# Bodies of their own for expert units of at most 128 rows in a fused FFN and mixture-of-experts kernel

**Profiler page.** How to read it: one execution, slowest core, us unless ns; L and a number is a source line. 1 busy time by engine, 2 the same in 40 slices (tenths; PEclk the granted TensorE clock), 3 DMA queues, 4 the chain that set the end, 5 groups by cost and what they waited for, 6 DMA issues and landing times.

```text
span 393.7 us, 11143 instructions
## 1 busy us (share of the span) xinstructions
PE 358.8 (91%) x2894; PEld 352.0 (89%) x2895; DVE 231.6 (59%) x670; ACT 245.1 (62%) x525; POOL 105.0 (27%) x92
## 2 busy tenths in 40 slices
PE   7799999999998899599999969999987999999960
PEld 7799999999987789599999959999987999999960
DVE  2354566657767956345455776557687555776430
ACT  3344466666764528457667886778788666887510
POOL 2000012343325502032123054121351333304251
PEclk9957999999999999989999998999999999999996
DMA  6940742122885559332133568137487433303042
GB/s 156 235 122 2 253 177 70 55 83 82 281 246 163 194 159 270 75 68 47 21 70 70 187 125 258 20 68 251 64 261 241 67 68 68 57 11 40 5 52 25
DMA packets 33885, 46.89 MB, mean 119 GB/s; under 512 B 3106, under 2 KB 29858, under 8 KB 33698
## 3 DMA queue, kind: packets, MB, share of 16 engines
q1 hardware_dynamic: 25568, 36.46, 30.4%
q0 software_dynamic: 7584, 9.85, 15.5%
q10 hardware_dynamic: 706, 0.24, 0.5%
HBM read 33.05 MB, written 15.59 MB: 124 GB/s over the span
## 4 chain that ended last, share of the span: by engine, by line
PE 72%; DMA 7%; issue 6%; ACT 4%; POOL 3%; SPq 3%; ACTq 2%; DVE 2%; POOLq 0%; DVEq 0%
PE hps L626 23%; PE yps L634 20%; PE yps L515 12%; PE hps L504 11%; PE xps L524 3%; DMA raw<-in_L_ffn_W 2%; DMA xu<-in_x_turned 2%; ACT g L888 2%; POOL expert_rows L454 2%; DMA expert_rows<-rows,idx 1%; PE rL L544 1%; PE yps L573 1%; POOL out_rows L485 1%; DMA xu<-expert_rows 1%; SPq L287 1%
## 5 line engine op out<-in xcount | busy, mean ns | idle before, releaser
L626 PE MATMUL hps<-xT,w1s 128*128 (+1 forms) x816 | 136.3, 303 | 12.3 <-ACT g L888 4.9
L962 DVE TENSOR_TENSOR hT<-g,hT 128x256 fp32r<-128x256 f32 (+1 forms) x200 | 89.6, 450 | 96.3 <-ACT hT L891 65.5
L634 PE MATMUL yps<-w2s,hT 128*128 (+1 forms) x888 | 129.2, 285 | 1.8 <-DVE hT L962 1.8
L626 PEld LDWEIGHTS hps<-xT,w1s 128*128 128x128 f32 x816 | 116.4, 190 | 15.5 <-issue 13.2
L634 PEld LDWEIGHTS yps<-w2s,hT 128*128 128x128 f32 x888 | 117.8, 191 | 2.2 <-DVE hT L962 2.1
L469 POOL DMA_INDIRECT out_rows<-ysb,yidx x39 | 64.2, 1647 | 176.6 <-DVE ysb L1291 170.9
L888 ACT ACTIVATE g<-hps,biasT 128x256 f32<-128x256 f32 (+1 forms) x128 | 64.6, 505 | 52.5 <-PE hps L626 50.1
L504 PE MATMUL hps<-xT,fc1T 128*128 128x256 f32 x384 | 58.4, 292 | 3.5 <-ACT g L782 1.5
L891 ACT ACTIVATE hT<-g 128x256 fp32r<-128x256 f32 (+1 forms) x128 | 57.8, 452 | 4.1
L454 POOL DMA_INDIRECT expert_rows<-rows,idx x32 | 33.3, 1042 | 98.8 <-DVE fillpos L1027 91.5
L515 PE MATMUL yps<-fc2T,hT 128*128 (+1 forms) x384 | 56.6, 289 | 1.0 <-DVE rows L985 1.0
(11 more groups left out here) (161 smaller groups left out, 223.1 us busy)
## 6 DMA issues: line engine op xcount, KB each, us to landing
raw<-in_L_ffn_W SPq DMA_DIRECT2D x16, 1024.0 KB, 7.1
xu<-expert_rows SPq DMA_DIRECT2D x16, 397.5 KB
expert_rows<-fill SPq DMA_DIRECT2D x8, 397.5 KB, 4.8
xu<-in_x_turned SPq DMA_DIRECT2D x8, 256.0 KB
raw<-in_fc_turned SPq DMA_DIRECT2D x4, 256.0 KB, 8.2
b2bc<-in_L_ffn_b SPq DMA_DIRECT2D x1, 1024.0 KB, 11.7
raw<-in_fc_turned SPq DMA_DIRECT2D x1, 768.0 KB, 12.7
out_rows<-ysb,yidx POOLq DMA_INDIRECT x39
```

Of the source, the lines that this page charges most:

```text
L626: mm = nc.tensor.matmul(hps[:, c % 2, 0:n_rows], w1s[:, a, k, c * P:(c + 1) * P], xT[:, bass.ds(v % 2, 1), b, k, 0:n_rows], start=(n == 0) ...
L634: mm = nc.tensor.matmul(yps[:, j, 0:D], hT[:, a, c, j * P:(j + 1) * P], w2s[:, bass.ds(slot, 1), b, c, :], start=(c == 0 and n == 0), stop ...
L962: nc.vector.tensor_tensor(hT[:, 1, c, 0:n_rows], g[:, c, 0:n_rows], hT[:, 0, c, 0:n_rows].bitcast(F32), ALU.subtract).then_inc(hsplit_done, 1)
```

**Timings so far.**

| what | value |
|---|---|
| time, median of 3 runs | 390.87 us (390.33 to 395.96) |
| the profiled execution's own time | 395.37 us |
| its span in the trace | 393.7 us |
| TensorE (PE) busy | 358.8 us, 91% of the span |
| ScalarE (ACT) busy | 245.1 us, 62% |
| VectorE (DVE) busy | 231.6 us, 59% |
| chain that ended last | PE 72%, DMA 7%, issue 6%, ACT 4% |
| first product of the experts (L626) | 816 matmuls, 136.3 us |
| gelu of the experts (L888) | 128 instructions, 64.6 us |
| granted TensorE clock, mean | 0.965 |

**Computes.**

```python
# x: (2, 1024, 256); cond: gelu(x @ fc1^T + fc1_b) @ [fc2 | expert of the batch]^T + bias
xt = cond(x, itok, ...).reshape(2048, 256)
S = sigmoid(xt @ Wg)                                   # (2048, 8)
G, I = top_k(S, 2)
h = gelu(einsum('nd,edf->enf', xt, W1) + b1[:, None])  # tanh form
y = einsum('enf,efd->end', h, W2) + b2[:, None]
combine = zeros((2048, 8)).at[arange(2048)[:, None], I].add(G)
return x + einsum('ne,end->nd', combine, y).reshape(x.shape)
```

**Patch.** Units of one tile take a third path. On TensorE the chunks 3 to 7 of their first product have 128 columns instead of 256 (chunks 0 to 2, in `open_unit`, and the last unit of all stay as they were). On ScalarE and VectorE the body for a unit exists a third time, with 128 columns in gelu, high half and low half; the branch that picks it lies inside the Else of the one before.

```diff
@@ expert_unit on TensorE @@
                 for c in range(BACK, C):
-                    unit_first(NV + i, c, e, WIDE if n_tiles == JW else UNIT)
+                    unit_first(NV + i, c, e, (P, UNIT, WIDE)[n_tiles - 1])
@@ ScalarE @@
                 with act.If(tiles_of > J):
                     expert_hidden(i, e, expert, opened, closed, WIDE)
                 with act.Else():
-                    expert_hidden(i, e, expert, opened, closed, UNIT)
+                    with act.If(tiles_of > 1):
+                        expert_hidden(i, e, expert, opened, closed, UNIT)
+                    with act.Else():
+                        expert_hidden(i, e, expert, opened, closed, P)
@@ VectorE @@
                 with dve.If(this.tiles > J):
                     expert_lows(i, e, opened, closed, WIDE, before)
                 with dve.Else():
-                    expert_lows(i, e, opened, closed, UNIT, before)
+                    with dve.If(this.tiles > 1):
+                        expert_lows(i, e, opened, closed, UNIT, before)
+                    with dve.Else():
+                        expert_lows(i, e, opened, closed, P, before)
```

**After the run.** The edit cost 23.0% of the run time.

| | before | with the change |
|---|---|---|
| time, median | 393.41 us (4 runs, 390.33 to 399.31) | 484.16 us (4 runs, 479.32 to 485.55) |
| ratio, 95% interval | | 1.2305 (1.223 to 1.238) |
| span of the profiled execution | 393.7 us | 477.5 us |
| TensorE busy | 358.8 us | 383.1 us |
| mean granted TensorE clock | 0.965 | 0.894 |

The change makes the kernel 23% slower. The median of the kernel before is that of the three executions known ahead of the prediction and one more, of 399.31 us. From the page of after: busy times; the granted clock in 40 slices; q14, one of two queues by which engines get their instructions (packets, MB, share; the other, q8, had 15 packets before and after); the shares of the chain that ended last; the two products of the experts (busy, mean ns, then idle time before them and its releaser).

The account below looks back on a forecast made before the run. TensorE is full elsewhere, but ScalarE sets the pace in the two thin units: 1.1 us saved in each, 2.2 us in all, mostly taken back for DMA and branches, about 0.7 us net, giving 390.2 us, range 388.5 to 392.6.

Parts of the forecast that it names:

- the change acts on few units: Timeline: only two units, 256 wide on ScalarE with a single tile, are affected; about 28.5 us together.
- two more branch levels cost a little: Branches picking the body: a small cost without its own figure, part of what cuts 2.2 us to 0.7 us net.
- The sizes of single narrow instructions on ScalarE: ScalarE's gelu and high half: 128 columns less take off 112 and 108 ns, 0.22 us per chunk.
- a deduction for transfers: Next unit's rows and weights by DMA, 0.70 busy: thin units partly wait; with branches, takes back most of 2.2 us.
- The way to the other side: TensorE's 128-column fp32r products at twice 0.12 us add 3.65 us per unit, ending near 395 us; no separate chance given.

Follow-up runs that it names:

- experiment 6: Kernel before with 60 never-run instructions in VectorE's loop (302 instructions) and 45 more ahead of it, so it begins 48 later: 398.91 us, one execution.

**Why the prediction was wrong.**

The main cause of the measured outcome is the code of VectorE's loop over units. A third body made it about 356 instructions long instead of 238, and at the place where it stood it no longer stayed loaded: VectorE stood still at each of the 15 jumps back to the loop's head (2.52 to 6.15 us) and, in units of at most 256 rows, at the jump over a body (2.02 us in one of them). Fourteen such stalls sum to 106.3 us in the trace. A third body of unchanged width alone, in the kernel before, took 483.81 us; the change without VectorE's part took 393.13 us; the change with 100 instructions that never run ahead of VectorE's loop took 397.56 us, against 484.16 us without them.

- The step that failed was the first one, "the change acts on few units". It holds for the arithmetic: two units of 17 have one tile. It does not hold for the code. The loop is one piece of program, and every unit goes through it, so that each turn paid, thin or not: of the 106.3 us, the two thin units had 14.47 and 14.56, the others the rest.
- It failed again as a term: the forecast put the code at "two more branch levels cost a little". That term, put at next to nothing without a row for it, was some 91 us (393.41 to 484.16).
- The sizes of single narrow instructions on ScalarE were right. A gelu went from 469 to 356 ns and a high half from 418 to 311 ns (by 113 and 107; 112 and 108 were forecast). What came of it per thin unit was 0.71 and 0.76 us, read in the change without VectorE's part, where 1.1 us was forecast before a deduction for transfers. In the time of that kernel (ratio to before 0.9987, interval 0.9939 to 1.0034) it can't be told from nothing.
- The way to the other side that the forecast named, a narrow fp32r product slower than a wide one, was not it: six products of 128 columns took 0.62 us from start to start, six of 256 columns 0.73.
- How some 4 to 15 us per unit on an engine that is 59% busy become 23%: behind the stall VectorE makes two low halves and then empties `yps`, for which TensorE's second product waits (63.2 us in 14 waits). TensorE had 59.5 us more idle time in the span, and behind the longest gaps it ran at a lower clock (0.50 for nearly 7 us after one of 12.29 us), which by the estimate above makes up nearly all of the other 24.3 us: 67.9 us of its busy time were at a granted clock of 0.50, where it had been 20.5.

The stalls go with code that comes in: VectorE stood still for 3.16 and 2.02 us behind two taken branches, with three packets, 0.02 MB, on the instruction queue q14 in the same stretch. The loop of 356 instructions stalled at one place and not 103 instructions later (484.16 and 397.56 us). The kernel before, with its loop lengthened to 302 instructions by some that never run, stayed loaded at two places 48 apart (392.97 and 398.91 us, one execution each). How much code stays loaded, and why the place counts, these runs do not show.

Could the profile of before have told it? It had the row: 12 packets on the instruction queue q14, and none between 179 us and the end of the span, for a loop that turned a dozen times in that stretch. That is a loop that stays loaded, and it was to grow from about 238 to 356 instructions, by half its length, which was a reason to ask whether it still would. What it could not have told is whether this place would be a good one for the longer loop.

**What to carry to other kernels.**

A specialised body inside a loop can be paid for by every turn of the loop, also by those that never enter the body: here 14 stalls of 106.3 us in all, 29.03 us of them (14.47 and 14.56) in the two units that used the new body. Before adding one, count the instructions of the loop on each engine (about 238 and 302 stayed loaded on VectorE in the places tried, 356 in one of two), and after it look at the instruction queue's packets and at idle time put down to issue behind a loop's jump: a handful of packets that stop after the first turns was good here (12 to 16 in all), a few in each turn (89 in all) went with a stall in each. For the loop of 356 instructions its place in the program mattered as well: an edit ahead of it took the loss away (484.16 to 397.56 us), and by the same token another might bring one, which no run showed (the 48 instructions of experiment 6 did not). I would rather shorten the loop (about 192 instructions, 399.83 us) than count on a lucky place; that is a judgement, since no run moved that loop.

**What the runs showed of the hardware that was not expected.**

- Behind taken branches, with packets on q14 in the same stretch (3 in 6.33 us), VectorE stood still for 2.02 and 3.16 us in the unit shown, for up to 6.15 us at one jump, and with three such jumps for up to 14.6 us before one instruction.
- A block of 100 instructions that are never run made a kernel faster by 86.6 us (484.16 to 397.56), by nothing but where it put the loop behind it.
- ScalarE's loop of about 312 instructions with three bodies, in the same program as VectorE's loop of about 238, showed no such stalls: 14 packets on q14 in the whole execution, 12 before, and no idle time of ScalarE put down to issue longer than 1.2 us.
- An fp32r product of 128 columns took 0.103 us from start to start (0.62 / 6) and one of 256 columns 0.122 us (0.73 / 6), both at a granted clock of 1.00: half the columns saved 15%.
